# Who issues the swaps of neighbour channels: SyncE's queue, or ScalarE's queue behind its copies

## The chip, the cores and the metric

The kernel runs on one core of a Trainium2 chip. The metric is the device time of one execution in microseconds (us). A core has five instruction streams that run side by side and meet through semaphores: TensorE (PE in the rows; PEld is its loading of weights), VectorE (DVE), ScalarE (ACT), GpSimd (POOL) and SyncE (SP), which here computes nothing and issues DMA transfers.

## What is computed

A decoder layer on 128 sequences of 64 rows and 128 channels: a selective-scan block, a retention block with rotated keys and queries, and a mixture of experts, each with a residual and a layer norm.

```python
h = a_t * h + bx_t                      # selective scan, 256 channels x 16 states, 64 steps
...
rot = jnp.stack((-x[..., 1::2], x[..., ::2]), axis=-1).reshape(x.shape)
return x * cos + rot * sin              # _xpos: keys and queries, neighbours swapped
...
retention = jnp.einsum('bqd,bkd->bqk', q, k) * mask[None, :, :]
out = jnp.einsum('bqk,bkv->bqv', retention, v)
...
out = jnp.einsum('nk,nkd->nd', combine, down_all)   # 16 experts, all computed, 2 weighted
...
x = _layernorm(x + _L0_attn_ref(x, ...)); x = _layernorm(x + _L0_xattn_ref(x, ctx_1024, ctx_1024, ...))
x = _layernorm(x + _L0_ffn_ref(x, ...))
```

Everything is float32. The rotation needs, beside each channel, its neighbour in the pair (0 with 1, 2 with 3 and so on).

## The kernel before

The 8192 rows are cut into 17 chunks: 15 of 512 rows and a first and last of 256. Work of several chunks is in flight together: while the scan runs over one chunk, the retention and the experts of the chunk before and the inputs of the chunk after are worked on. The order is written by hand. Each engine walks through "ticks", 64 to a full chunk, and the table `AT` says at which tick of its chunk a step stands; within a tick the order is that of the code. Each engine runs its list strictly in order, and a semaphore wait holds up all that stands behind it.

VectorE makes for each of 32 steps of a chunk a drive (L796) and two scans (L804), and between them the products `gu` of the experts (L895) and the gating `gate_z` of the scan's output (`y_gated`, L810). ScalarE makes the decays of the scan (L754; seven buffers ahead), all copies out of PSUM (`copy`, L595), the `silu` of the experts (L726), and table loads between functions. TensorE sums the scan's reads in `y_bank` (L371 with `read`), and takes for all else one of three PSUM banks in turn (`take`); a bank is free again when the step that reads it has run. GpSimd multiplies states by read-out rows (`read`, L934), rotates keys and queries (`k_rot`, `q_rot`, L949 and L957) and weighs the experts (`hid`, L973).

For a chunk's keys ScalarE copies them from PSUM into half 0 of `k_pair` (`k_copy`, L653 to L656). SyncE waits for that copy, and then issues two transfers inside SBUF: odd rows of half 0 into even rows of half 1, and even into odd (`k_swap`, L1043 to L1046; 64 partitions of 512 floats each). GpSimd's `k_rot` waits for both. Queries go the same way through `q_copy` (L670), `q_swap` (L1048 to L1051) and `q_rot`. In the same list SyncE issues the loads of the scan's rows (`bc_all`, 1 MB, L1039), of the experts' weights (`comb_all`, L1065), of `x` and context, and the stores.

Three steps near `q_copy` matter below. `x1T` (L663) copies the residual, from which `q_mm` makes the queries. `xT` (L614) is ScalarE's copy of the transposed input of the chunk after next, and it stands some entries behind `q_copy` on ScalarE. TensorE's `xb_mm` (L394 to L397, rows `bank<-xT,w_in` of 512 columns) waits for that copy (L396), and all of TensorE's later work stands behind it, the `y_bank` sums too, for which `y_gated` waits (in rows: `gate_z<-gate_z,y_bank`).

Of the kernel before, what the change touches and what calls it, by code (L numbers as in the profile page):

```python
# [10 lines left out]
P = 128  # L11
# [78 lines left out]
    "q": [(87, 82)],  # L90
    "ret": [(101, 90)],
    "bc_store": [(-31, -27)],
    "k_swap": [(65, 45)],
    "q_swap": [(75, 57)],
    "comb_store": [(130, 120)],
    "x_load": [(-56, -88)],
    "ctx_load": [(-47, -38)],
# [48 lines left out]
def decoder_layer(nc, io, out_dram):  # L146
    ctx = ExitStack()
    with ctx:
        def sb(name, shape, dt=F32):
            return ctx.enter_context(nc.sbuf_tensor(name, shape, dt))  # L150
# [72 lines left out]
        k_pair = sb("k_pair", [P, 2, CHUNK])  # L223
        q_pair = sb("q_pair", [P, 2, CHUNK])
# [43 lines left out]
        def at(c, index=0, per=1):  # L268

            return per * c + index + 1  # L270

        def subs_before(c):

            return FIRST_SUB[max(c, 0)]
# [7 lines left out]
        def width(c):  # L282

            return SUB * SUBS_OF[c]

        def blocks_of(c):
            return width(c) // P

        def uses(before, buffer, buffers):

            return (before - buffer + buffers - 1) // buffers

        def rows_of(tensor, c):
            rows = tensor.rearrange("b t d -> (b t) d")[SUB * subs_before(c):SUB * subs_after(c), :]
            return rows.rearrange("(q p) d -> p q d", p=P)
# [47 lines left out]
        def due(tick, name):  # L343
            return DUE[name].get(tick, ())
# [246 lines left out]
        def _(e):  # L591
            w = Passed(e)

            def copy(out, in_):
                return e.activation(out, in_, ACT.Copy, scale=1.0)  # L595
# [16 lines left out]
            for tick in range(FIRST_TICK, LAST_TICK):  # L612
# [40 lines left out]
                for c in due(tick, "k_copy"):  # L653
                    w.wait_ge(S["k_mm"], at(c))
                    w.wait_ge(S["score_mm"], at(c - 1))
                    copy(k_pair[:, 0, 0:width(c)], bank_of["k", c][:, 0:width(c)]).then_inc(S["k_copy"], 1)  # L656

                for c, sub in due(tick, "yT"):
                    w.wait_ge(S["yT_mm"], subs_before(c) + sub + 1)
# [10 lines left out]
                for c in due(tick, "q_copy"):  # L670
                    w.wait_ge(S["q_mm"], at(c))
                    w.wait_ge(S["score_mm"], at(c - 1))
                    copy(q_pair[:, 0, 0:width(c)], bank_of["q", c][:, 0:width(c)]).then_inc(S["q_copy"], 1)
                for c in due(tick, "r1_var"):
                    w.wait_ge(S["r1_var_mm"], at(c))
                    w.wait_ge(VAR_EPS[LN2], at(c - 1))
                    of_block = bank_of["r1_var", c][:, 0:2 * blocks_of(c)].rearrange("p (q i) -> p q i", i=2)
                    e.activation(r1_var[:, 0:blocks_of(c)], of_block[:, :, 0], ACT.Copy, bias=LN_EPS * LN_EPS,
                                 scale=1.0).then_inc(S["r1_var"], 1)
# [64 lines left out]
                for j in EXP_DUE.get(tick, ()):  # L744
                    half, n = divmod(j, SUB_STEPS)
                    c = CHUNK_OF[half]
# [230 lines left out]
        def _(e):  # L977
            w = Passed(e)
# [44 lines left out]
            for tick in range(FIRST_TICK, LAST_TICK):  # L1023

                for c in due(tick, "bc_store"):
                    w.wait_ge(S["proj"], at(c))
                    for buffer in range(BC_BUFS):
                        w.wait_ge(BC_LOAD[buffer], 16 * uses(GROUPS * subs_before(c - 1), buffer, BC_BUFS))
                    e.dma_start(bc_dram[c % 2][0:SUBS_OF[c], :, :].rearrange("s n t -> n s t"),
                                proj[DT_RANK:PROJ, 0:width(c)].rearrange("n (s t) -> n s t", t=SUB)).then_inc(  # L1030
                                    S[f"bc_store{c % 2}"], 16)
                if tick % (GROUP_STEPS * TICKS) == 0 and 0 <= (group := tick // (GROUP_STEPS * TICKS) + BC_AHEAD) < ALL_SUBS * GROUPS:
                    half, g = divmod(group, GROUPS)
                    c = CHUNK_OF[half]
                    sub = half - FIRST_SUB[c]
                    w.wait_ge(S[f"bc_store{c % 2}"], 16 * (c // 2 + 1))
                    w.wait_ge(S["read"], GROUP_STEPS * (group - BC_BUFS + 1))
                    rows = bc_dram[c % 2][sub, 2 * GROUP * g:2 * GROUP * (g + 1), :].rearrange("n t -> (n t)")
                    e.dma_start(bc_all[group % BC_BUFS][:, :, :, :].rearrange("p two n t -> p (two n t)"),  # L1039
                                rows.unsqueeze(0).to_broadcast([P, 2 * GROUP * SUB])).then_inc(  # L1040
                                    BC_LOAD[group % BC_BUFS], 16)

                for c in due(tick, "k_swap"):  # L1043
                    w.wait_ge(S["k_copy"], at(c))
                    for side in (0, 1):
                        e.dma_start(k_pair[side:P:2, 1, 0:width(c)], k_pair[1 - side:P:2, 0, 0:width(c)]).then_inc(S["k_swap"], 16)  # L1046

                for c in due(tick, "q_swap"):  # L1048
                    w.wait_ge(S["q_copy"], at(c))
                    for side in (0, 1):  # L1050
                        e.dma_start(q_pair[side:P:2, 1, 0:width(c)], q_pair[1 - side:P:2, 0, 0:width(c)]).then_inc(S["q_swap"], 16)  # L1051

                for c in due(tick, "comb_store"):
                    w.wait_ge(S["combT"], at(c))
                    for buffer in range(COMBS):
                        w.wait_ge(COMB_LOAD[buffer], 32 * uses(PAIRS * (c - 1), buffer, COMBS))
                    e.dma_start(comb_dram[c % 2][:, 0:width(c)], combT[:, 0:width(c)]).then_inc(S[f"comb_store{c % 2}"], 16)
                for c, pair in due(tick, "comb_load"):
                    index = pair + 1
                    use = PAIRS * c + pair  # L1060
                    w.wait_ge(S[f"comb_store{c % 2}"], 16 * (c // 2 + 1))
                    w.wait_ge(S["hid"], use - COMBS + 1)
                    for i in range(2):
                        row = comb_dram[c % 2][2 * index - 2 + i:2 * index - 1 + i, 0:width(c)]
                        e.dma_start(comb_all[use % COMBS][i * EXPERT_DIM:(i + 1) * EXPERT_DIM, 0:width(c)],  # L1065
                                    row.to_broadcast([EXPERT_DIM, width(c)])).then_inc(COMB_LOAD[use % COMBS], 16)

                for c in due(tick, "x_load"):
                    if c < 2:
                        continue  # L1070
                    w.wait_ge(S["xT_mm"], at(c - 2))
                    e.dma_start(x_t[c % 2][:, 0:blocks_of(c), :], rows_of(io["x"], c)).then_inc(S[f"x_load{c % 2}"], 16)
                for c in due(tick, "ctx_load"):
                    if c < 2:
                        continue
                    w.wait_ge(S["ctxT_mm"], at(c - 2))
                    e.dma_start(ctx_t[c % 2][:, 0:blocks_of(c), :], rows_of(io["ctx_1024"], c)).then_inc(S[f"ctx_load{c % 2}"], 16)
                for c in due(tick, "store"):
                    w.wait_ge(NORMED[LN3], at(c))
                    e.dma_start(rows_of(out_dram, c), y_out[c % 2][:, 0:blocks_of(c), :]).then_inc(S[f"store{c % 2}"], 16)  # L1080
# [44 lines left out]
```

## Time and profile before

| what | value |
|---|---|
| median of 2 runs | 1151.16 us (1150.64 to 1151.69) |
| the profiled execution, its own time | 1153.04 us |
| its span, first to last instruction | 1151.2 us |
| busy PE / DVE / ACT / POOL, us of the span | 1056.0 / 1064.4 / 993.8 / 971.1 |
| the same as shares | 92% / 92% / 86% / 84% |
| DMA transfers by SP: `k_pair`, `q_pair`, each | 34 issues, median 2.1 and 2.5 us to landing |
| mean granted TensorE clock, share of full | 0.962 |

The shares are averages over a start of about 190 us in which the stages fill, a steady stretch of twelve equal chunks (189.4 to 988.8 us, about 66 us a chunk) and an end. Busy time does not count the issuing of transfers. In a row of the timeline the columns are start, length, engine, line, operation, output and inputs, shapes and count; where the engine sat idle before it by more than the pipeline's own gap, a bracket says how long and who ended it. Rows of one kind that follow each other are merged into one with xcount.

### The profile page before, as it was taken

How to read it: one execution, taken by the hardware profiler on the slowest of the kernel's cores; microseconds unless marked ns; L12 is line 12 of the kernel's file. 1: busy time of each engine (PE TensorE's matmuls, PEld its weight loads, DVE VectorE, ACT ScalarE, POOL GpSimd, SP SyncE). 2: the span in 40 equal slices, each digit the busy share in tenths (PEclk: the TensorE clock that was granted, in tenths of full speed). 3: DMA queues.
4: the chain of work that ended last, by engine and by line, in shares of the span. 5: the costliest groups of instructions: out<-in, count | busy, mean ns of one | idle time of the engine just before them, and what ended most of it. 6: DMA issues, size and time to landing. Idle time of an engine off the chain costs nothing. (4 is left out here: it accounts for less than half of the span.)

```text
span 1151.2 us, 18257 instructions
## 1 busy us (share of the span) xinstructions
PE 1056.0 (92%) x5831; PEld 740.9 (64%) x5831; DVE 1064.4 (92%) x1492; ACT 993.8 (86%) x2176; POOL 971.1 (84%) x590
## 2 busy tenths in 40 slices
PE   5687888999999999999999999999999999989998
PEld 2465666666766676676666667566666666666666
DVE  2999999999999999999999999999999999999632
ACT  6788798999989899998989999898999989898443
POOL 0587798989989898998988899898989989898954
PEclk8677899999999999999999999999999999999999
DMA  6553443555554545555545555654545655344222
GB/s 164 214 174 135 174 171 139 166 200 188 186 181 150 187 163 198 186 183 198 180 147 159 193 192 180 199 175 164 170 174 187 212 195 190 134 158 162 87 71 73
DMA packets 84111, 194.49 MB, mean 169 GB/s; under 512 B 17288, under 2 KB 47936, under 8 KB 67632
## 3 DMA queue, kind: packets, MB, share of 16 engines
q1 hardware_dynamic: 84016, 193.33, 49.9%
q8 instruction: 46, 0.75, 0.3%
q14 instruction: 49, 0.40, 0.1%
HBM read 179.14 MB, written 5.77 MB: 161 GB/s over the span
## 5 line engine op out<-in xcount | busy, mean ns | idle before, releaser
L934 POOL TENSOR_TENSOR read<-state,bc_all 128x1024 f32<-128x1024 f32 x256 | 604.0, 2364 | 126.9 <-DVE state L804 110.5
L804 DVE TENSOR_TENSOR_SCAN state<-decay,drive_bank 128x512 f32<-128x512 f32 (+1 forms) x464 | 595.9, 1317 | 0.4
L754 ACT ACTIVATE decay<-delta,a_neg 128x252 f32<-128x252 f32 x1024 | 424.8, 494 | 0.9
L796 DVE TENSOR_TENSOR drive_bank<-dx_bank,bc_all 128x512 f32<-128x512 f32 (+1 forms) x496 | 329.0, 703 | 3.5 <-DMA bc_all<-bc_dram 1.6
L371 PE MATMUL y_bank<-ident,read 128*128 128x128 f32 x2048 | 280.2, 282 | 27.3 <-POOL read L934 27.3
L371 PEld LDWEIGHTS y_bank<-ident,read 128*128 128x128 f32 x2048 | 241.2, 145 | 98.9 <-POOL read L934 56.4
L973 POOL TENSOR_TENSOR hid<-gu,comb_all 128x512 f32<-128x512 f32 (+1 forms) x136 | 164.9, 1213 | 15.9 <-DVE gu L895 11.8
L362 PEld LDWEIGHTS down_bank<-down_w,hid 128*128 128x128 f32 x1024 | 129.4, 192 | 37.2 <-issue 30.7
L362 PE MATMUL bank<-x2T,gate_w 128*128 128x512 f32 (+1 forms) x272 | 137.7, 598 | 9.7 <-ACT delta L734 4.2
L362 PE MATMUL down_bank<-down_w,hid 128*128 128x128 f32 x1024 | 134.7, 277 | 2.6 <-POOL hid L973 0.8
L362 PE MATMUL bank<-x2T,up_w 128*128 128x512 f32 (+1 forms) x272 | 132.2, 580 | 1.0 <-ACT xc L710 0.9
L726 ACT ACTIVATE silu<-bank 128x512 f32<-128x512 f32 (+1 forms) x153 | 87.4, 572 | 44.1 <-PE bank L362 42.3
L895 DVE TENSOR_TENSOR gu<-silu,bank 128x512 f32<-128x512 f32 (+1 forms) x136 | 87.8, 646 | 35.3 <-PE bank L362 22.8
L754 ACT ACT_TABLE_LOAD x79 | 101.4, 1283 | 1.4
L362 PEld LDWEIGHTS bank<-x2T,gate_w 128*128 128x128 f32 x272 | 43.3, 192 | 33.2 <-issue 9.3
L362 PEld LDWEIGHTS bank<-x2T,up_w 128*128 128x128 f32 x272 | 46.0, 194 | 26.7 <-issue 17.9
L362 PE MATMUL bank<-xT,w_tap 128*128 128x512 f32 (+7 forms) x136 | 58.8, 578 | 0.0
L726 ACT ACT_TABLE_LOAD x43 | 55.2, 1283 | 0.8
L943 POOL TENSOR_TENSOR dx<-xc,delta 128x512 f32<-128x512 f32 x32 | 40.8, 1276 | 16.9 <-ACT delta L734 16.9
L764 DVE SCALAR_TENSOR_TENSOR conv<-bank,conv_w,conv 128x504 f32<-128x504 f32 (+5 forms) x51 | 35.3, 693 | 13.3 <-ACT conv L621 13.1
L949 POOL TENSOR_TENSOR k_pair<-k_pair,xpos 128x1024 f32<-128x1024 f32 (+1 forms) x17 | 38.0, 2233 | 5.8 <-DMA k_pair<-k_pair 5.8
L362 PEld LDWEIGHTS bank<-xT,w_tap 128*128 128x128 f32 x136 | 26.5, 203 | 23.8 <-issue 23.0
(128 smaller groups left out, 1383.4 us busy)
## 6 DMA issues: line engine op xcount, KB each, us to landing
bc_all<-bc_dram SPq DMA_DIRECT2D x128, 1024.0 KB, 5.5
comb_all<-comb_dram SPq DMA_DIRECT2D x240, 128.0 KB, 2.9
x_in<-in_x_dram SPq DMA_DIRECT2D x15, 256.0 KB, 6.2
ctx_in<-in_ctx_dram SPq DMA_DIRECT2D x15, 256.0 KB, 6.9
k_pair<-k_pair SPq DMA_DIRECT2D x30, 128.0 KB, 2.1
q_pair<-q_pair SPq DMA_DIRECT2D x30, 128.0 KB, 2.5
out_dram<-y_out SPq DMA_DIRECT2D x15, 256.0 KB, 3.1
comb_all<-comb_dram SPq DMA_DIRECT2D x32, 64.0 KB, 2.6
```

What stands on the lines that cost most here:

```text
L362: return e.matmul(out, lhsT, rhs, start=start, stop=stop, skip_group_check=True)
L371: return e.matmul(out, in_, identity[0:n, 0:n], is_transpose=True, start=start, stop=stop, skip_group_check=True)
L726: e.activation(silu[total % 2][:, 0:width(c)], bank_of["gate", c, index][:, 0:width(c)], ACT.Silu, scale=1.0).then_inc(S["silu"], 1)
L754: done = e.activation(seqs(decay_t[j % DECAYS][:, i, h, :])[:, :, 1:T], seqs(delta[c % 2][:, h, sub * SUB:(sub + 1) * SUB])[:, :, 1:T], AC ...
L764: return e.scalar_tensor_tensor(out=out, in0=in0, scalar=scalar, in1=in1, op0=op0, op1=op1)
L796: e.tensor_tensor(drive_bank[:, a:b, :, :], dx_bank[:, :, :].unsqueeze(1).to_broadcast(shape), bc_all[group % BC_BUFS][:, 0, PAIR * i + a: ...
L804: e.tensor_tensor_scan(states(state_t[j % STATE_BUFS], a, b), states(decay_t[j % DECAYS], a, b), states(drive_bank, a, b), 0.0, ALU.mult, ...
L895: e.tensor_tensor(target[:, 0:width(c)], silu[total % 2][:, 0:width(c)], bank_of["up", c, index][:, 0:width(c)], ALU.mult).then_inc(S["gu" ...
L934: e.tensor_tensor(read_t[j % READS][:, :, :, :], state_t[j % STATE_BUFS][:, :, :, :], bc_all[group % BC_BUFS][:, 1, PAIR * i:PAIR * (i + 1 ...
L943: e.tensor_tensor(dx[sub][:, :, :], xc[c % 2][:, :, cols], delta[c % 2][:, :, cols], ALU.mult).then_inc(S["dx"], 1)
L949: e.tensor_tensor(pair, pair, xpos[:, 2:4, :].unsqueeze(2).to_broadcast([P, 2, width(c) // T, T]), ALU.mult).then_inc(S["k_rot"], 1)
L973: e.tensor_tensor(hid[index % 3][:, 0:width(c)], gu[index % 2][:, 0:width(c)], comb_all[use % COMBS][:, 0:width(c)], ALU.mult).then_inc(S[ ...
```

## The change

The two swap steps leave SyncE's list and `AT`. ScalarE issues the same two transfers itself, in the same entry as the copy that they move, after waiting on that copy's own semaphore. GpSimd's waits and the amounts moved are as before.

```diff
@@ AT
-    "k_swap": [(65, 45)],
-    "q_swap": [(75, 57)],
@@ block.scalar
                     copy(k_pair[:, 0, 0:width(c)], bank_of["k", c][:, 0:width(c)]).then_inc(S["k_copy"], 1)
+                    w.wait_ge(S["k_copy"], at(c))
+                    for side in (0, 1):
+                        e.dma_start(k_pair[side:P:2, 1, 0:width(c)], k_pair[1 - side:P:2, 0, 0:width(c)]).then_inc(S["k_swap"], 16)
...
                     copy(q_pair[:, 0, 0:width(c)], bank_of["q", c][:, 0:width(c)]).then_inc(S["q_copy"], 1)
+                    w.wait_ge(S["q_copy"], at(c))
+                    for side in (0, 1):
+                        e.dma_start(q_pair[side:P:2, 1, 0:width(c)], q_pair[1 - side:P:2, 0, 0:width(c)]).then_inc(S["q_swap"], 16)
@@ block.sync
-                for c in due(tick, "k_swap"):
-                    w.wait_ge(S["k_copy"], at(c))
-                    for side in (0, 1):
-                        e.dma_start(k_pair[side:P:2, 1, 0:width(c)], k_pair[1 - side:P:2, 0, 0:width(c)]).then_inc(S["k_swap"], 16)
-
-                for c in due(tick, "q_swap"):
-                    w.wait_ge(S["q_copy"], at(c))
-                    for side in (0, 1):
-                        e.dma_start(q_pair[side:P:2, 1, 0:width(c)], q_pair[1 - side:P:2, 0, 0:width(c)]).then_inc(S["q_swap"], 16)
```

On ScalarE, around the copy of the queries of a steady chunk, this stood before:

```order
L726 ACTIVATE silu<-bank 128x512 [waits s_gu,s_gate_mm]
L595 ACTIVATE q_pair<-bank 128x512 [waits s_q_mm]
L726 ACTIVATE silu<-bank 128x512 [waits s_gu,s_gate_mm]
L754 ACT_TABLE_LOAD
L754 ACTIVATE decay<-delta,a_neg 128x4x63 [waits s_state]
L754 ACTIVATE decay<-delta,a_neg 128x4x63 x3
L595 ACTIVATE xT<-bank 128x512 [waits s_xT_mm]
```

And this stands there now (the lines of the changed file differ by a few):

```order
L730 ACTIVATE silu<-bank 128x512 [waits s_gu,s_gate_mm]
L593 ACTIVATE q_pair<-bank 128x512 [waits s_q_mm]
L677 DMA q_pair<-q_pair 64x512 [waits s_q_copy]
L677 DMA q_pair<-q_pair 64x512
L730 ACTIVATE silu<-bank 128x512 [waits s_gu,s_gate_mm]
L758 ACT_TABLE_LOAD
L758 ACTIVATE decay<-delta,a_neg 128x4x63 [waits s_state]
L758 ACTIVATE decay<-delta,a_neg 128x4x63 x3
L593 ACTIVATE xT<-bank 128x512 [waits s_xT_mm]
```

Two transfers have moved in between the copy and the next `silu`, the first of them behind a wait for the copy itself; the table load, the decays and `xT` now stand behind both. The same two entries stand behind each `k_copy`. On SyncE, in the same part of the program, this stood before:

```order
L1046 DMA k_pair<-k_pair 64x512 [waits s_k_copy]
L1046 DMA k_pair<-k_pair 64x512
L1057 DMA comb_dram<-combT 16x512 [waits s_comb_load1,s_comb_load2,s_comb_load0,s_combT]
L1065 DMA comb_all<-comb_dram 64x512 [waits s_hid,s_comb_store0]
L1065 DMA comb_all<-comb_dram 64x512
L1039 DMA bc_all<-bc_dram 128x2048 [waits s_read]
L1072 DMA x_in<-in_x_dram 128x4x128 [waits s_xT_mm]
L1051 DMA q_pair<-q_pair 64x512 [waits s_q_copy]
L1051 DMA q_pair<-q_pair 64x512
L1065 DMA comb_all<-comb_dram 64x512 [waits s_hid]
L1065 DMA comb_all<-comb_dram 64x512
```

And this now:

```order
L1051 DMA comb_dram<-combT 16x512 [waits s_comb_load1,s_comb_load2,s_comb_load0,s_combT]
L1059 DMA comb_all<-comb_dram 64x512 [waits s_hid,s_comb_store0]
L1059 DMA comb_all<-comb_dram 64x512
L1043 DMA bc_all<-bc_dram 128x2048 [waits s_read]
L1066 DMA x_in<-in_x_dram 128x4x128 [waits s_xT_mm]
L1059 DMA comb_all<-comb_dram 64x512 [waits s_hid]
L1059 DMA comb_all<-comb_dram 64x512
```

The four swap entries are gone, and the loads of experts' weights no longer stand behind the wait for `q_copy`. The lists of TensorE, VectorE and GpSimd hold the same entries in the same order as before.

## Rows read from the trace of the kernel before

**Rows 1.** Windows: span, busy us of PE, PEld, DVE, ACT, POOL; clock, DMA share, GB/s.
```profile
657.90:723.70 65.80, 63.04 (x361) 44.02 (x360) 65.57 (x92) 61.68 (x135) 60.36 (x35) 1.00 0.54 182
189.40:988.80 799.40, 764.85 (x4320) 532.72 (x4320) 788.68 (x1093) 739.58 (x1609) 724.65 (x420) 0.99 0.54 180
```
**Rows 2.** Swaps by tile `k_pair`, then `q_pair`: duration ns min/median/max, first and last start.
```profile
L1046 SPq DMA_DIRECT2D k_pair<-k_pair x34: 470/524/891, 66.8 to 1102.6; - x34
L1051 SPq DMA_DIRECT2D q_pair<-q_pair x34: 466/546/599, 72.5 to 1105.1; - x34
```
**Rows 3.** Timeline of SP in one steady chunk, 661 to 670 us.
```profile
661.47 0.33 SPq L1057 DMA_DIRECT2D comb_dram<-combT  x1
...
664.23 0.58 SPq L1039 DMA_DIRECT2D bc_all<-bc_dram  x1
...
668.46 1.13 SPq L1051 DMA_DIRECT2D q_pair<-q_pair  x2
```
**Rows 4.** Timeline of ACT in the same chunk, 657 to 673 us.
```profile
657.86 0.58 ACT L595 ACTIVATE k_pair<-bank 128x512 f32<-128x512 f32 x1
...
662.76 0.60 ACT L726 ACTIVATE silu<-bank 128x512 f32<-128x512 f32 x1
664.39 0.60 ACT L720 ACTIVATE gate_z<-bank 128x512 f32<-128x512 f32 x1 [1.03 <-PE bank L362]
...
667.84 0.60 ACT L595 ACTIVATE q_pair<-bank 128x512 f32<-128x512 f32 x1 [1.12 <-PE bank L362]
668.70 0.60 ACT L726 ACTIVATE silu<-bank 128x512 f32<-128x512 f32 x1 [0.26 <-PE bank L362]
...
672.35 0.60 ACT L595 ACTIVATE xT<-bank 128x512 f32<-128x512 f32 x1
```
**Rows 5.** Timeline of PE in the same chunk.
```profile
672.15 1.04 PE L371 MATMUL y_bank<-ident,read 128*128 128x128 f32 x8
673.10 1.10 PE L362 MATMUL bank<-xT,w_in 128*128 128x512 f32 x2
...
689.87 1.04 PE L371 MATMUL y_bank<-ident,read 128*128 128x128 f32 x8
```
**Rows 6.** Timeline of DVE in the same chunk.
```profile
664.44 0.68 DVE L895 TENSOR_TENSOR hid<-silu,bank 128x512 f32<-128x512 f32 x1
...
689.70 1.22 DVE L804 TENSOR_TENSOR_SCAN state<-decay,drive_bank 128x512 f32<-128x512 f32 x1
690.94 0.69 DVE L810 TENSOR_TENSOR gate_z<-gate_z,y_bank 128x512 f32<-128x512 f32 x1
```
**Rows 7.** Timelines of ACT and DVE four chunks earlier.
```profile
405.62 0.59 ACT L595 ACTIVATE xT<-bank 128x512 f32<-128x512 f32 x1
...
424.23 0.67 DVE L810 TENSOR_TENSOR gate_z<-gate_z,y_bank 128x512 f32<-128x512 f32 x1
```
**Rows 8.** Waits, 189.4 to 988.8 us: waiter, awaited, us in total, times, longest.
```profile
ACT xT L595 <- PE bank L371: 2.9, 4, 1.5
...
DVE gate_z L810 <- PE y_bank L371: 0.7, 4, 0.2
```
**Rows 9.** Waits of POOL and DVE over the whole span, the same columns.
```profile
POOL hid L973 <- DMA comb_all<-comb_dram: 3.3, 4, 1.1
...
DVE drive_bank L796 <- DMA bc_all<-bc_dram: 1.6, 1, 1.6
```
**Rows 10.** Timeline of ACT in the end, 1101 to 1105 us.
```profile
1101.65 0.38 ACT L595 ACTIVATE k_pair<-bank 128x256 f32<-128x256 f32 x1 [0.19 <-PE bank L362]
1102.15 0.21 ACT L740 ACTIVATE soft<-soft 128x4 f32<-128x4 f32 x1
```
**Rows 11.** PE's timeline, four matmuls in two chunks; windows as in rows 1, granted clock third-last.
```profile
589.71 3.56 PE L362 MATMUL bank<-y_gatedT,w_out 128*128 128x512 f32 x4
...
657.59 1.97 PE L362 MATMUL bank<-y_gatedT,w_out 128*128 128x512 f32 x4
...
590.00:591.00 1.00, 1.00 (x2) 0.38 (x2) 0.99 (x2) 1.00 (x4) 0.00 (x0) 0.50 0.00 0
```

## The prediction

> **What bounds the kernel now.** I read the windows by chunk first. In a steady chunk VectorE is busy 65.57 of 65.80 us, and over the twelve steady chunks 788.7 of 799.4; ScalarE is busy 61.68 of 65.80 [rows 1]. So VectorE sets the pace, and whatever makes it wait is paid in full. ScalarE has about 4 us a chunk to spare on paper; whether it has them at the two places of the change is the question.
>
> So I read the timelines of the four engines around the two copies. Behind `k_copy` ScalarE runs on to the `silu` of 662.76, then waits 1.03 us before `gate_z`, and 1.12 us before `q_copy` [rows 4]. Those waits are for TensorE. Behind `q_copy` it waits only 0.26 us before the next `silu`, and then nothing idles up to the copy `xT`, which ends at 672.95 [rows 4]. TensorE's `xb_mm` starts at 673.10, 0.15 us behind that copy [rows 5], and from there it is back to back up to the `y_bank` sums of 689.87, whose end at 690.91 VectorE's `y_gated` needs: it starts at 690.94, while the scan before it had ended at 690.92 [rows 5, 6]. From the start of `xT` to the start of `y_gated` there are 18.59 us here, and 18.61 in the chunk four earlier [rows 4, 6, 7]. So `xT`, TensorE and `y_gated` are one rigid chain with the bound engine at its end. VectorE waits there only 0.7 us in all twelve chunks [rows 8], because both sides arrive together: there is no slack.
>
> Last I read the waits for DMA: over the whole span VectorE loses 1.6 us to `bc_all` and GpSimd 3.3 us to `comb_all` [rows 9].
>
> **The change part by part.** *Swaps off SyncE.* SyncE loses 68 issues. Nothing bound waits for it: the DMA waits of [rows 9] bound the gain at 1.6 + 3.3, about 5 us; I take 0, since none of it falls in the steady stretch that the swaps run in. The swaps also do not start earlier. SyncE stood ready and issued the query swap at 668.46, 0.02 us behind the copy's end at 668.44 [rows 3, 4]; ScalarE cannot do it sooner.
>
> *Swaps onto ScalarE.* It must let its copy finish, issue two transfers, and then go on. The trace has no transfer issued by ScalarE, so I bound one issue by SyncE's rows: 0.33 us at the least (`comb_store`), 0.52 to 0.55 for these same swaps as medians, 0.89 at the most [rows 2, 3]; below that, nothing, if ScalarE's issuing ran beside its activations. I take the row of the very same pair, 1.13 us [rows 3], because the descriptors are the same ones. Against nothing speaks that the list is strictly in order and the copy has been waited out, so that there is no earlier activation left to run beside it.
>
> The Trainium skill, Perfetto Trace Analysis, DMA Instruction — HWDGE, says that the profiled length of an issue is the time for which the sequencer is held, and that it is free for its next instruction only at the end. By that the 1.13 us are lost to ScalarE whole; no row here can show it, as ScalarE issues nothing before.
>
> *Behind `k_copy`.* Two issues and the drained pipeline make about 1.2 us. The `silu` at 662.76 ends at 663.36, and VectorE takes it at 664.44: 1.08 us of slack [rows 4, 6]. The wait of 1.03 us before `gate_z` swallows the rest [rows 4], so that `q_copy` comes when it came. Cost: 0.1 to 0.2 us on VectorE, which then waits that much less at `y_gated` for what follows below: nothing by itself. Without that cover it would be 1.2 us.
>
> *Behind `q_copy`.* The `silu` of 668.70 can start at 668.46 + 1.13 = 669.59, and with a restart of some hundredths at about 669.65: 0.95 late. The table load and four decays follow unbroken, so `xT` is 0.95 late, `xb_mm` too, and 18.6 us later `y_gated`. The decays have seven buffers, and VectorE's list of waits names no decay, so I take their scans to be on time. Where ScalarE today waits before `xT`, that wait is cover: 2.9 us in four of the twelve chunks, the longest 1.5 [rows 8]; of the longest only 0.95 counts, which leaves 2.9 - 0.55 = 2.35. Sum for the steady stretch: 12 x 0.95 - 2.35 = 9.05 us. After `y_gated` all engines are late by the same amount, so the next chunk starts with today's slacks and pays again.
>
> *Start and end.* In the first two chunks stages are still filling, and I take nothing. In the last chunk all hangs on latency: `k_copy` ends at 1102.03 and ScalarE's next work starts at 1102.15 [rows 10], so the swap there pushes it by 1.13 - 0.12, about 1 us, and with it the residual, the queries and the experts behind. I take 1.
>
> *Sum.* 9.05 + 1 = 10 us. The profiled execution took 1153.0 us, 1.8 more than its span of 1151.2; its runs without a profile have the median 1151.2. So 1163 for a profiled run, and about 1161 for the median: 0.9% slower, below the 2% (23 us) that I count as a difference that can be told.
>
> With 0.33 us an issue the delay is 0.66 + 0.05 + 0.02 - 0.26 = 0.47; the four waits then cover at most 0.47 + 1.4 = 1.9, and the sum is 12 x 0.47 - 1.9 + 0.5 = 4.2: 1155. With 0.89 it is 1.59: 12 x 1.59 - 2.9 + 1.6 = 17.8: 1169. These are the ends of this case.
>
> **The rivals.**
> *The issue is free.* If ScalarE hands the transfers over in a tenth of a microsecond, the 0.26 us wait hides both and nothing changes: 1151. For it: all of ScalarE's waits near the swaps are for TensorE, so small delays vanish. Against: SyncE's shortest issue, 0.33 [rows 3].
>
> *SyncE's relief pays.* The loads behind the swaps go out earlier, and the last waits for `comb_all` and `bc_all` go: at most 5 us [rows 9], 1146. Against: these waits lie outside the steady stretch. It can't reach 2%.
>
> *The two queues hold each other up (slower by more than 2%).* If an issue of ScalarE has to wait out one that SyncE has in hand, each costs up to 0.58 more, a `bc_all` issue [rows 3]. The pair is then 1.13 + 1.16 = 2.29 and `xT` 2.1 late: 12 x 2.1 - 2.9 + 2.2 = 24.5, so 1176. It decides from about 1.07 us an issue, where 12 x 2.0 - 2.9 + 2 is 23. For it: one issue of SyncE took 0.89 where the median is 0.52 [rows 2]. Against: before the swap SyncE is through with its issues of 664.23 and waits, and the loads that stood behind the query swap will go out some microseconds ahead of it. The same page and section of the Trainium skill has descriptor generation locked for one sequencer at a time, which is what this rival needs.
>
> *The clock.* Four matmuls took 3.56 us at 589.71 and 1.97 at 657.59; in the former the granted clock was at its lower level, 1.2 GHz (0.50) [rows 11]. The change gives TensorE a new hole of about 1 us ahead of `xb_mm` in most chunks. If each of the twelve brought such a fall, 12 x 1.6 = 19 us come on top: 1180. Against: most chunks already have holes of that size without a fall, the clock of the chunk in [rows 1] being 1.00.
>
> **How the numbers follow.** Forecast (1155 to 1169): 0.62. Free issue (1150 to 1153): 0.15. Relief: 0.04. Queues: 0.12. Clock: 0.07. Predicted is the likeliest, 1161. The range runs from 1150, the free issue, to 1173, short of most of the two slow rivals: about 0.8. Faster by over 2%: 0.01. Slower by over 2%: the queues, most of whose cases end near the border, and the larger part of the clock: 0.16. Within 2%: 0.83.
>
> **What would show it.** In ScalarE's timeline, between `q_copy` and the next `silu`, two transfers of some 0.55 us each, and that `silu` no longer waiting for TensorE. `xb_mm` still 0.15 us behind `xT`, now with TensorE idle before it by about 0.9 us; `y_gated` waiting for `y_bank` about 0.9 us in most steady chunks, some 9 in all against 0.7; chunks of 66.7 instead of 65.8 us. `gate_z` behind `k_copy` with its 1.03 us wait nearly gone and `q_copy` where it was. The forecast is wrong if ScalarE's issues differ much from SyncE's, or if VectorE loses its time at the first `silu` instead of at `y_gated`.

## The result, and the profile after

The changed kernel took 1190.21 us (median of 11 runs, 1175.31 to 1197.33); the kernel before took 1149.93 beside it (10 runs). The ratio is 1.031 [1.0268, 1.0352]: 3.1% slower, outside the predicted range of 1150 to 1173. The profiled run took 1187.82 us with a span of 1186.0, 34.8 more than before.

The page of the kernel after: the row of busy time, the queue that is new, and three kinds of transfer (count, KB of each, us from issue to landing).

```profile
PE 1059.6 (89%) x5831; PEld 742.1 (63%) x5831; DVE 1068.3 (90%) x1492; ACT 994.2 (84%) x2176; POOL 971.5 (82%) x590
...
q10 hardware_dynamic: 5440, 8.39, 2.2%
...
x_in<-in_x_dram SPq DMA_DIRECT2D x15, 256.0 KB, 7.1
...
k_pair<-k_pair ACTq DMA_DIRECT2D x30, 128.0 KB, 2.1
q_pair<-q_pair ACTq DMA_DIRECT2D x30, 128.0 KB, 4.7
```

No engine has much more work than before (VectorE 1068.3 us); the time is waiting. The windows of the kernel after (columns as in [rows 1]): the twelve steady chunks together, the best of them, and the worst.

```profile
190.18:1018.88 828.70, 776.25 (x4321) 538.92 (x4322) 792.24 (x1093) 740.65 (x1608) 725.02 (x420) 0.98 0.53 173
326.15:392.84 66.69, 63.24 (x361) 44.01 (x361) 65.84 (x92) 61.57 (x136) 60.41 (x35) 1.00 0.54 179
597.02:670.71 73.69, 66.32 (x360) 46.28 (x360) 66.20 (x92) 61.76 (x135) 60.46 (x35) 0.93 0.53 163
```

Against 799.40 us in [rows 1], the steady stretch is 29.3 us longer while VectorE works 3.6 us more: it waits. The rest of the loss lies almost all in the last three chunks. Chunks are not all 66.7 us, as forecast; they run from 66.69 to 73.69. Taken apart by the timelines, the 29.3 us are 21 between the starts of `k_copy` and `xT`, 7 between `xT` and `y_gated` and 1 behind it. The 7 lie in four chunks, in which TensorE first waited 2.1 to 5.0 us for x and the granted clock of the chunk was 0.93 to 0.98; in the other eight the stretch from `xT` to `y_gated` kept its 18.6 us.

The timeline of ScalarE in the worst chunk of the kernel after answers to [rows 4].

```profile
597.02 0.58 ACT L593 ACTIVATE k_pair<-bank 128x512 f32<-128x512 f32 x1
597.63 1.12 ACTq L657 DMA_DIRECT2D k_pair<-k_pair  x2
598.80 1.69 ACT L758 ACTIVATE decay<-delta,a_neg 128x252 f32<-128x252 f32 x4 [1.20 <-issue]
...
601.35 0.57 ACT L593 ACTIVATE combT<-bank 16x512 f32<-16x512 f32 x1
...
603.23 0.60 ACT L730 ACTIVATE silu<-bank 128x512 f32<-128x512 f32 x1
603.73 0.59 ACT L724 ACTIVATE gate_z<-bank 128x512 f32<-128x512 f32 x1
...
607.00 0.60 ACT L593 ACTIVATE q_pair<-bank 128x512 f32<-128x512 f32 x1 [1.12 <-PE bank L360]
607.62 1.12 ACTq L677 DMA_DIRECT2D q_pair<-q_pair  x2
608.85 0.60 ACT L730 ACTIVATE silu<-bank 128x512 f32<-128x512 f32 x1 [1.25 <-issue]
...
617.00 0.60 ACT L593 ACTIVATE xT<-bank 128x512 f32<-128x512 f32 x1 [4.56 <-PE bank L369]
```

The pair of issues takes 1.12 us where 1.13 was forecast, `gate_z` has lost its wait, and `q_copy` stands 9.98 us behind `k_copy` as before. But `xT` waits 4.56 us for TensorE. TensorE's timeline there shows what for, and its waits over the steady stretch (us in total, times, longest) that this is no single case; the row of the kernel before is the third fence. The fourth says where VectorE pays in the kernel after.

```profile
615.88 1.09 PE L369 MATMUL bank<-ident,x_in 128*128 128x128 f32 x4 [5.00 <-DMA x_in<-in_x_dram]
```
```profile
PE bank L369 <- DMA x_in<-in_x_dram: 18.9, 11, 5.0
...
PE bank L360 <- ACT xT L593: 2.0, 4, 0.9
```
```profile
PE bank L371 <- DMA x_in<-in_x_dram: 2.5, 3, 1.4
```
```profile
DVE conv L768 <- ACT conv L619: 11.3, 6, 5.1
...
DVE gate_z L814 <- PE y_bank L369: 3.4, 12, 1.3
```

TensorE transposes the next chunk's input, `x_in`, ahead of `xT`, and the input has not landed. The load is issued by SyncE. Its timeline after, then before with ScalarE's copy `combT`:

```profile
601.95 0.33 SPq L1051 DMA_DIRECT2D comb_dram<-combT  x1
603.53 1.09 SPq L1059 DMA_DIRECT2D comb_all<-comb_dram  x2
604.66 0.58 SPq L1043 DMA_DIRECT2D bc_all<-bc_dram  x1
605.29 0.43 SPq L1066 DMA_DIRECT2D x_in<-in_x_dram  x1
```
```profile
660.87 0.57 ACT L595 ACTIVATE combT<-bank 16x512 f32<-16x512 f32 x1
...
663.07 1.11 SPq L1065 DMA_DIRECT2D comb_all<-comb_dram  x2
...
664.85 0.43 SPq L1072 DMA_DIRECT2D x_in<-in_x_dram  x1
```

Here lies the chain that the prediction did not follow. `combT` is the fourth thing behind `k_copy` on ScalarE. SyncE's list stands in order behind it: the store of `combT`, the load that reads the store back, `bc_all`, and then `x_in`. The key swap puts `combT` 4.33 us behind `k_copy` instead of 3.01, so `x_in` is issued 8.27 behind it (605.29 - 597.02) instead of 6.99 (664.85 - 657.86). On the page the load lands 6 to 7 us later (6.2 before, 7.1 after), and TensorE comes to it 13.7 us behind `k_copy` where nothing holds it up: just when the load lands. So 1.3 us of delay turn a load that was mostly in time into one that is nearly always late. The 5.0 us of the chunk shown are more than that delay: there the load took 10.5 us to land, the longest of all. Behind `xT` the delay runs through `xb_mm` to VectorE. There `conv`, the first entry that needs a copy of `xb_mm`'s result, waits most (11.3 us), and `y_gated` 3.4.

### The profile page after: what moved, and what is told of

Its sections match the earlier page's. It is cut to its first block and busy times, and to the rows that moved or that the text cites. A ratio compares the mean times of both kernels' runs of the same rounds, so it can differ in the third digit from the quotient of the medians.

```text
span 1186.0 us, 18257 instructions
## 1 busy us (share of the span) xinstructions
PE 1059.6 (89%) x5831; PEld 742.1 (63%) x5831; DVE 1068.3 (90%) x1492; ACT 994.2 (84%) x2176; POOL 971.5 (82%) x590
## 5 line engine op out<-in xcount | busy, mean ns | idle before, releaser
L758 ACT ACTIVATE decay<-delta,a_neg 128x252 f32<-128x252 f32 x1024 | 425.0, 494 | 20.2 <-issue 19.3
L360 PE MATMUL bank<-x2T,up_w 128*128 128x512 f32 (+1 forms) x272 | 134.7, 589 | 0.4 <-ACT xc L714 0.4
L369 PE MATMUL bank<-ident,gate_z 128*128 128x128 f32 x128 | 21.1, 289 | 22.5 <-DVE logits L855 22.0
```

Source lines behind the costliest of these rows:

```text
L360: return e.matmul(out, lhsT, rhs, start=start, stop=stop, skip_group_check=True)
L369: return e.matmul(out, in_, identity[0:n, 0:n], is_transpose=True, start=start, stop=stop, skip_group_check=True)
L758: done = e.activation(seqs(decay_t[j % DECAYS][:, i, h, :])[:, :, 1:T], seqs(delta[c % 2][:, h, sub * SUB:(sub + 1) * SUB])[:, :, 1:T], AC ...
```

## The experiments

Theory A: the query swap costs about 0.95 us a chunk through `xT`, as forecast, and the key swap costs through `combT` and the late load of x. Rivals: B1, the swaps' removal from SyncE's list lets other loads go earlier, and they crowd x's load; B2, the second queue itself slows the transfers; C, the clock. "x early" moves SyncE's load of x 14 ticks ahead in the list, so that nothing of this chunk's `combT` stands before it:

```
-    "x_load": [(-56, -88)],
+    "x_load": [(-70, -102)],
```

| swaps issued by ScalarE | x load in its place | x early |
|---|---|---|
| none | 1 | e4: 0.9944 [0.9912, 0.9977], 1144.83 us |
| keys | e1: 1.0184 [1.0144, 1.0224], 1172.47 us | e5: 0.9959 [0.9939, 0.998], 1147.86 us |
| queries | e2: 1.0102 [1.0063, 1.0142], 1163.61 us | e10: 1.0119 [1.0039, 1.02], 1163.75 us |
| both | after: 1.031 [1.0268, 1.0352], 1190.21 us | e3: 1.0172 [1.0117, 1.0227], 1172.37 us |

All ratios are against the kernel before on the same chip (medians 1149.9 to 1154.5; it had 1154.5 beside e7, e10 and e11), so runs are compared by their ratios. Traces are of one execution each.

**e1, keys alone.** Against the changed kernel, the query swap goes out of ScalarE's list and back into SyncE's:

```
+    "q_swap": [(75, 57)],
...
                     copy(q_pair[:, 0, 0:width(c)], bank_of["q", c][:, 0:width(c)]).then_inc(S["q_copy"], 1)
-                    w.wait_ge(S["q_copy"], at(c))
-                    for side in (0, 1):
...
+                for c in due(tick, "q_swap"):
+                    w.wait_ge(S["q_copy"], at(c))
+                    for side in (0, 1):
...
```

> Only the swap of the keys is issued by ScalarE; that of the queries stays on SyncE, behind its wait for q_copy. Theory A (late x load): the key swap delays combT on ScalarE, SyncE's list stands behind combT's store, so the x load is issued about 8.3 us behind k_copy instead of 7.0, while TensorE still wants it 13.7 behind k_copy; landing stays at 5.4 to 7.4 us after issue, TensorE waits for it some 0.5 to 1.5 us in most steady chunks, and the kernel takes 1157 to 1168. Theory B (two queues share the DMA engines): the key swap has landed before the x load goes out, so nothing collides: 1150 to 1153. Theory C (only ScalarE's own time, as in the prediction): the key swap is covered: 1150 to 1152.

1172.47 us, ratio 1.0184. TensorE's waits in the steady stretch, and SyncE's load of the chunk whose `k_copy` starts at 599.00:

```profile
PE bank L370 <- DMA x_in<-in_x_dram: 15.1, 11, 4.1
```
```profile
607.27 0.43 SPq L1069 DMA_DIRECT2D x_in<-in_x_dram  x1
```

The load goes out 8.27 behind `k_copy`. The swap that the forecast put at nothing costs 20.8 us alone.

**e2, queries alone.** The key swap stays in SyncE's list (the same edit with k and q exchanged).

> Only the swap of the queries is issued by ScalarE; that of the keys stays on SyncE. Theory A: the x load keeps its 7.0 us behind k_copy and TensorE waits for it little more than before (2.5 us in the steady stretch), so what is left is ScalarE's own 0.95 us a chunk: 1158 to 1164. Theory B: the swap's packets on the second queue and the loads of comb_all, which no longer wait for q_copy, still slow the x load to landings of 7 us and more, TensorE waits for it 10 us and more in all: 1165 to 1180. Theory C: 1161.

1163.61 us, ratio 1.0102. Windows of two neighbouring chunks, and TensorE's waits:

```profile
391.55:458.23 66.68, 63.23 (x361) 44.05 (x361) 65.73 (x92) 61.66 (x135) 60.35 (x35) 1.00 0.51 180
458.23:524.92 66.69, 63.05 (x361) 44.14 (x361) 65.74 (x92) 61.66 (x136) 60.37 (x35) 1.00 0.53 179
```
```profile
PE bank L361 <- ACT xT L594: 8.2, 10, 0.9
```

This is nearly the predicted kernel: chunks of 66.7 us, TensorE waiting up to 0.9 us for `xT`, 12 us more in all by the medians. (The traced execution took 1158.58 us, and its span is only 5.6 us longer than that of the kernel before: two of its steady chunks have a granted clock below 1.00, against five.) VectorE does not pay at `y_gated`, though:

```profile
DVE drive_bank L798 <- DVE state L806: 7.2, 12, 0.9
...
DVE gate_z L812 <- PE y_bank L370: 2.1, 12, 0.2
```

It pays most of it at a drive, 6.6 us ahead of `y_gated`. In the chunk from 391.55 that drive starts at 418.85, 0.57 us late, behind ScalarE's copy `dx_bank`, which it also needs and which ends at 418.76; the scan named in the row had long ended.

**e3, both swaps on ScalarE, x early.**

> The changed kernel with the x load issued 14 ticks (about 14 us) earlier. Theory A: TensorE's waits for the x load (18.9 us in the steady stretch) go, and what is left is ScalarE's own time of about 9 us and the end: 1157 to 1164. Theory B in its strong form (the second queue slows other transfers too, or the clock falls for another reason): 1175 or more. Theory C has no place for the x load and expects the time of the changed kernel, 1190.

1172.37 us, ratio 1.0172. No wait for x is left, TensorE's waits for `xT` rise to 10.6 us in twelve, and about 16 us come back (1.031 to 1.0172). It was expected lower. The windows show why:

```profile
189.23:255.98 66.75, 63.11 (x361) 44.06 (x361) 65.83 (x92) 61.11 (x133) 60.44 (x35) 1.00 0.54 177
255.98:323.71 67.73, 64.46 (x360) 44.68 (x360) 66.09 (x92) 61.42 (x136) 60.38 (x35) 0.97 0.53 177
323.71:392.46 68.75, 65.12 (x362) 44.80 (x361) 65.98 (x91) 61.85 (x135) 60.45 (x35) 0.98 0.50 174
```

At full clock a chunk takes the expected 66.7 us, but nine of the twelve have a granted clock of 0.97 or 0.98 and take 1 to 2 us more. So rival C has a share here. The same four matmuls as in [rows 11], at the start of two chunks:

```profile
528.67 1.97 PE L360 MATMUL bank<-y_gatedT,w_out 128*128 128x512 f32 x4
...
596.88 3.58 PE L360 MATMUL bank<-y_gatedT,w_out 128*128 128x512 f32 x4
```

From 597 to 599 us the granted clock is 0.50, the lower level (1.2 GHz). TensorE had just waited 1.50 us for VectorE's `logits` and 0.52 for ScalarE's `v_t`, as it had ahead of the slow four in [rows 11] (1.46 and 0.52): the kernel before has these waits too. The end, from the third-last chunk on, is also 8.2 us longer than in e4.

**e4, the kernel before with x early.**

> The kernel before with the same earlier x load, the control for the run beside it. TensorE's 2.5 us of waits for the load in the steady stretch go, so all theories expect 1146 to 1150; a gain of more than 5 us would say that the load cost the kernel before more than its waits show.

1144.83 us, ratio 0.9944: faster than both kernels, and by more than expected, so x's load had cost the kernel before a little too. It is the best version found.

**e5, keys on ScalarE, x early.**

> Only the key swap on ScalarE (that of the queries on SyncE), and the x load 14 ticks earlier. Theory A: the key swap cost 21 us because it made the x load late; with the load out of the way it costs what the first silu loses, about 0.2 us a chunk: 1145 to 1150, beside 1145 for the kernel before with the early load. Theory D (the key swap costs in another way too, by more falls of TensorE's clock or by what ScalarE is late with elsewhere): 1153 or more.

1147.86 us, ratio 0.9959. Windows of one chunk, and ScalarE's timeline in it:

```profile
454.24:520.25 66.01, 63.20 (x361) 44.09 (x361) 65.63 (x92) 61.60 (x135) 60.46 (x35) 1.00 0.52 181
```
```profile
454.85 1.12 ACTq L658 DMA_DIRECT2D k_pair<-k_pair  x2
456.01 1.69 ACT L756 ACTIVATE decay<-delta,a_neg 128x252 f32<-128x252 f32 x4 [1.20 <-issue]
```

ScalarE is held for the same 1.20 us as in e1, and it costs 3 us over e4 where it cost 20.8. So most of the price of the key swap is paid through x's load, not through the first `silu`. The 3 us are a net: a chunk at full clock takes 66.01 us instead of 65.73, 3.4 in twelve, and the end is 5.3 longer, but one chunk is below full clock where e4 has four.

**e6, a pause in place of the key swap.** The kernel before, both swaps on SyncE; ScalarE waits out `k_copy` and makes two copies that nobody reads.

```
                     copy(k_pair[:, 0, 0:width(c)], bank_of["k", c][:, 0:width(c)]).then_inc(S["k_copy"], 1)
+                    w.wait_ge(S["k_copy"], at(c))
+                    for i in range(2):
+                        copy(pause[:, i, :], w_in[:, 0:448])
```

> The kernel before, all swaps on SyncE, but ScalarE waits for its copy of the keys and then makes two copies of 448 columns that nothing uses, about 1.1 us, in place of the two issues. Theory A: what counts is the time, not the queue: combT, the stores behind it and the x load are late by about 1.1 us, as with the key swap alone: 1165 to 1176. Theory B (the second queue is what slows the loads): the time of the kernel before, 1150 to 1153.

1172.66 us, ratio 1.0151 [1.0097, 1.0204]. ScalarE's pause and SyncE's load in the chunk whose `k_copy` starts at 458.43:

```profile
459.04 1.04 ACT L596 ACTIVATE pause<-w_in 128x448 f32<-128x448 f32 x2
```
```profile
466.50 0.43 SPq L1076 DMA_DIRECT2D x_in<-in_x_dram  x1
```

The load is issued 8.07 behind `k_copy`, and the kernel loses most of what e1 lost without one transfer on a second queue. It is the time on ScalarE that counts; B2 is not needed for the keys alone.

**e7, the same pause behind `q_copy`**, with the wait on `S["q_copy"]`.

> The kernel before, all swaps on SyncE, but ScalarE waits for its copy of the queries and makes two copies of 448 columns that nothing uses, about 1.1 us, in place of the two issues. Theory A: the time counts, not the queue: chunks of 66.6 us and 1160 to 1166, as with the query swap alone (1163.6). Theory B (the second queue): 1150 to 1153.

1158.31 us, ratio 1.0043 [1.0011, 1.0075]; TensorE waits 4.9 us for `xT`, 0.6 at most, and undisturbed chunks take 66.40. Less than expected: the `silu` starts 0.98 us behind this `q_copy`, with the two issues 1.25, and the loss shrinks with it. A loss without a second queue speaks for time on ScalarE rather than for B2.

**e8, the changed kernel with SyncE held where it used to wait.**

```
+    "q_hold": [(75, 57)],
...
+                for c in due(tick, "q_hold"):
+                    w.wait_ge(S["q_copy"], at(c))
```

> The changed kernel, but SyncE still waits for q_copy where the query swap stood in its list, and issues nothing there: the loads of comb_all go out behind q_copy as before. Theory B1 (the loads of comb_all, let go earlier, crowd the x load): the x load lands about 1 us sooner and the kernel takes 1178 to 1184. Theory B2 (the query swap's packets come between, from the second queue, or nothing comes between and it is the late issue alone): 1187 to 1192 as the changed kernel.

1200.19 us, ratio 1.0384 [1.0316, 1.0452]: no better than after, and TensorE's wait for x is 20.2 us. B1 falls.

**e9, both swaps later on ScalarE, x early**: the keys behind `combT`, the queries behind `xT`.

```
+    "k_swap": [(73, 66)],
+    "q_swap": [(83, 71)],
```

> Swaps issued by ScalarE, but later in its list: the keys' behind the copy combT, the queries' behind the copy xT; and the x load 14 ticks earlier. Theory A with the prediction's term for xT: the place behind the copy costs, not the issue as such; the chain from combT through SyncE and that from xT to y_gated are free, the 1.1 us fall into ScalarE's waits, and the first silu loses some 0.2 us a chunk: 1145 to 1151. If ScalarE's time counts wherever it is spent: 1165 or more, as the changed kernel with the early load (1172).

1201.56 us, ratio 1.0428 [1.0369, 1.0487]: the slowest of all, where 1145 to 1151 was expected. The waits of GpSimd and VectorE in the steady stretch, then ScalarE's timeline:

```profile
POOL q_pair L967 <- DMA q_pair<-q_pair: 55.2, 12, 5.3
...
DVE state L814 <- POOL read L944: 42.7, 24, 3.0
```
```profile
611.51 0.58 ACT L595 ACTIVATE x1T<-bank 128x512 f32<-128x512 f32 x1
611.64 0.47 ACTq L702 DMA_DIRECT2D k_pair<-k_pair  x1
611.99 0.58 ACT L668 ACTIVATE r_sq<-bank 128x512 f32<-128x512 f32 x1
612.14 0.97 ACTq L702 DMA_DIRECT2D k_pair<-k_pair  x1
612.47 0.57 ACT L595 ACTIVATE combT<-bank 16x512 f32<-16x512 f32 x1
613.20 1.28 ACT L736 ACT_TABLE_LOAD   x1 [0.17 <-issue]
```

ScalarE now loses little: the issues run beside activations. But the query swap is issued 4.4 us behind `q_copy` (623.80 against 619.43), GpSimd stands at the rotation of the queries for 55 us, and the scans, whose buffers its `read` frees, stand behind it. The experiment missed its aim and shows a second consumer: the swap's own landing.

**e10, queries on ScalarE, x early.**

> Only the query swap on ScalarE, and the x load 14 ticks earlier. Theory A (the query swap costs ScalarE's 0.95 us on the chain xT, xb_mm, y_gated, in nearly every chunk): the same 12 us over its own control with the early load (1145) as without it (1163.6 against 1151.7): 1155 to 1160, undisturbed chunks of 66.7 us. If the query swap costs by making loads late: 1145 to 1150. If it costs much more with the early load, as the pair with both swaps suggests (1172 against 1148 with the key swap alone): 1165 to 1172.

1163.75 us, ratio 1.0119 [1.0039, 1.02], above what A gave. Two neighbouring chunks:

```profile
258.59:326.33 67.74, 64.47 (x360) 44.75 (x360) 66.01 (x92) 61.51 (x136) 60.37 (x35) 0.97 0.53 177
326.33:395.09 68.76, 65.13 (x362) 44.80 (x361) 65.99 (x91) 61.77 (x137) 60.47 (x35) 0.98 0.52 174
```

In the traced execution, which took 1175.12 us, all twelve chunks are below full clock, eleven of them like one of these. TensorE waits 10.6 us for `xT` as in e3, and `xT` comes 0.99 us later than in e4, as A says; the rest of this trace's loss against e4 goes with the clock and with an end 5.4 us longer. The interval does not separate the query swap's cost here from that in e2.

**e11, one of the two query transfers on ScalarE**, the other on SyncE (`side in (0,)` here, `side in (1,)` there).

> One of the two transfers of the query swap is issued by ScalarE, the other by SyncE as before; keys on SyncE. Theory A: xT is late by one issue, 0.55 us, and the restart, less the 0.26 us wait: about 0.4 us a chunk, chunks of 66.1 us, 1155 to 1158. If the wait for the own copy (the drained pipeline) is what costs: 1160 to 1165. If the second queue costs: about half of the 12 us of the query swap alone.

1158.2 us, ratio 1.0051 [1.0015, 1.0087]. Half the issues cost half of e2; undisturbed chunks take 66.1 us.

## Why the prediction was wrong

**Swaps off SyncE, 0.** Nothing speaks against it: no pairing shows a gain. But the term was read from too few waits. The list of [rows 9] holds the DMA waits of VectorE and GpSimd, and "none of it falls in the steady stretch" holds for those alone: TensorE waited there for x's load, 2.5 us in three chunks.

**The price of an issue, 1.13 us the pair.** Right: 1.12 us, and ScalarE idles 1.20 us behind `k_copy` and 1.25 behind `q_copy`. Here the rule cited from the Trainium skill (Perfetto Trace Analysis, DMA Instruction — HWDGE (DVE, Sync)), that the sequencer is held for the profiled length, agrees: the `silu` behind the issues starts 0.11 us after they end (608.85 against 607.62 + 1.12).

**Behind `k_copy`, "nothing by itself".** This step failed, and with it the forecast. Its two covers held: `gate_z` lost its wait and `q_copy` stayed in place. VectorE's first `hid` waits little (e5: 2.6 us in all). But the step asked only who waits for the next `silu` and for `gate_z`. It did not ask for each copy between `k_copy` and that `silu` who waits for it, and `combT` is among them, with SyncE's whole list behind it. e1 measured 20.8 us, e5 with x's load moved ahead in that list 3, and e6 had most of it with no issue at all. The sign was in the trace before: of the 2.9 us of ScalarE's waits before `xT` [rows 8], which the sum counts as cover, 2.5 were TensorE's wait for x.

**Behind `q_copy`, 12 x 0.95 - 2.35.** Right in size where it stands alone: e2 cost 12 us against the 10 of the whole sum, with chunks of 66.68 against 65.73 to 65.74 at full clock in e4 and before. The mechanism held up to TensorE; VectorE paid at a drive and not at `y_gated`. In the changed kernel it shows only in the chunks where x's load was in time (four waits, 2.0 us): where x is late by more, `xT` is late for that, and the query swap's 0.95 lies beside that wait. Even so the two swaps alone, 1.8% and 1.0%, add up to nearly the 3.1% of both: what the overlap saves comes back. With both, x's load lands later (7.1 us on the page, 6.4 in e1) and TensorE waits 18.9 us for it instead of 15.1; why it lands later is open.

**The end, 1 us.** Too small: from the start of the third-last chunk to the end of the span it took 4.7 us more (167.1 against 162.4). With the key swap alone it takes 164.9 (e1), with the query swap alone 162.2 (e2); why both cost more than the two apart is open.

**The rivals.** Free issue and relief are ruled out by the 1.12 us and by e1 and e2. Two queues holding each other up: the issue lengths exclude the price it was given (2.29 us the pair), and e6 gives the keys' loss without it. That the query swap lands in 4.7 us instead of 2.5 is real, and GpSimd waits 1.8 us for it in the steady stretch; but the second queue alone does not make it so, as it landed in 2.6 us in e10, and in 3.2 in e6, where SyncE issued all. That two queues slow x's load when both swaps are on ScalarE is not ruled out: 7.1 us after and 7.3 in e8 are the longest medians of all runs. The clock has a share: eight of the twelve steady chunks were below 1.00 (five before). Chunks lie on average 1.1 us above 66.7 in e3's trace and 1.5 in e10's, against 0.5 above 65.73 in e4's. Part of it follows late loads: in the worst chunk the clock is 0.50 from 616 to 619, behind the wait of 5.0 us. Why e2 and e5 have two and one such chunks, and e10's trace twelve, is open. Being late is not by itself why x's load lands later: in e1 and e6, as late or nearly so, it lands in 6.4 and 6.2 us on the page.

**The signs.** Transfers of 0.55 us, the lost `gate_z` wait and `q_copy` in place came as listed; chunks of 66.7 and `xb_mm` 0.9 us late came in e2 and in the full-clock chunks of e3; in the changed kernel one chunk of twelve took 66.7. The 9 us of `y_gated` waiting for `y_bank` came nowhere: 2.1 in e2, 3.4 in the changed kernel. The list had no sign for a load, as the step had no load in it.

## What to carry to other kernels

An instruction put into an engine's list delays everything behind it up to the next wait that swallows it, so go through every instruction in that stretch and ask who waits for each, other engines' queues included: a queue that stands in order behind one small copy carries the delay on to loads that have nothing to do with it. Two delays that meet at one wait count there as the larger one, but they can bring new losses together, so measure each part of a change alone and together. Where a load lands just when it is wanted, issue it earlier first: that alone gained 0.56% here, and made the key half of the change nearly harmless.

## What was not expected of the hardware

An issue cost ScalarE its whole length here where the copy just before it had still to be waited out: 1.20 and 1.25 us of idling for the pair. In e9, where `k_copy` had long ended, two issues of 0.47 and 0.97 us ran beside `x1T`, `r_sq` and `combT`, and ScalarE idled 0.17 us; for the query pair of e9 it idled 0.58. The landing time of x's load, always 256 KB, was 6.2 us on the page before, 7.1 after, and 5.3 in e4, where it was issued earlier; single loads of the kernel after took up to 10.5.
